# Transfers of 125 partitions issued as 112 and 13, and the initial state written after the node rows

**Profiler page.** The page is one execution under the profiler, slowest core; times in us unless marked ns, Lnnn a source line. Parts: engine busy times, 40 slices in busy tenths (PEclk is TensorE's granted clock), DMA queues, the critical chain, the costliest instruction groups (busy, mean ns, idle before and its releaser), DMA issues.

```text
span 3688.7 us, 60448 instructions
## 1 busy us (share of the span) xinstructions
PE 2658.8 (72%) x10478; PEld 1708.8 (46%) x10478; DVE 2643.1 (72%) x5850; ACT 1705.6 (46%) x4267; POOL 2193.6 (59%) x1786
## 2 busy tenths in 40 slices
PE   1367637777777777777777777777777777169998
PEld 1246414444444444444444444444444444168887
DVE  3373658778888888888888888888888888534545
ACT  0122245555555555555555555555555555024443
POOL 0010157777888888888888888888888888300000
PEclk9696757777777777777777777777777777559999
DMA  3331245555555555555555555555555555200000
GB/s 111 99 93 48 61 112 132 130 123 129 131 133 133 132 131 129 129 131 133 134 132 131 130 129 132 132 134 132 131 130 128 132 132 124 78 23 14 17 19 19
DMA packets 398586, 401.51 MB, mean 109 GB/s; under 512 B 200174, under 2 KB 331833, under 8 KB 398125
## 3 DMA queue, kind: packets, MB, share of 16 engines
q0 software_dynamic: 211200, 226.32, 25.8%
q1 hardware_dynamic: 187365, 174.97, 17.7%
HBM read 348.04 MB, written 50.44 MB: 108 GB/s over the span
## 4 chain that ended last, share of the span: by engine, by line
PE 39%; DVE 27%; issue 13%; ACT 7%; DMA 6%; SPq 5%; DVEq 2%; ACTq 0%; POOL 0%; POOLq 0%
PE bank L992 18%; DVE early L1509 7%; DVE shared L1582 6%; ACT early L1162 5%; PE encP L953 4%; DVE early L1503 4%; DMA window_table<-early 3%; PE hdP L1074 2%; PE bank L1074 2%; PE encP L1063 2%; PE bank L995 2%; PE hdP L1063 2%; SPq L497 2%; PE bank L984 2%; DVE early L1567 1%
## 5 line engine op out<-in xcount | busy, mean ns | idle before, releaser
L752 POOL DMA_INDIRECT shared<-node_table,src_g x1650 | 2117.6, 1283 | 550.5 <-issue 537.1
L992 PE MATMUL bank<-shared 125*128 125x264 f32 x3300 | 991.0, 450 | 136.6 <-DVE shared L1582 135.5
L1503 DVE TENSOR_TENSOR early<-early,hdP 125x528 f32<-125x528 f32 x880 | 585.4, 665 | 359.3 <-ACT early L1162 358.0
L992 PEld LDWEIGHTS bank<-shared 125*128 125x128 f32 x3300 | 682.1, 218 | 341.6 <-DVE shared L1582 227.5
L1162 ACT ACTIVATE early<-encP 125x528 f32<-125x528 f32 x880 | 506.4, 575 | 681.4 <-PE encP L953 679.8
L1509 DVE TENSOR_REDUCE early<-early 125x16 f32<-125x528 f32 x880 | 581.1, 660 | 0.0
L953 PE MATMUL encP<-WencP,xnT 21*125 21x264 bf16 x1650 | 449.8, 355 | 132.4 <-ACT early L1162 61.5
L1169 ACT ACTIVATE shared<-iota_w,xnT 125x128 f32<-125x128 f32 x1650 | 533.9, 388 | 0.0
L1582 DVE TENSOR_TENSOR shared<-shared 125x768 f32<-125x768 f32 x550 | 520.6, 947 | 0.5 <-ACT shared L1187 0.5
L957 PE MATMUL hdP<-xnT,MT_mem 126*125 126x264 bf16 x1650 | 455.9, 362 | 0.0
L953 PEld LDWEIGHTS encP<-WencP,xnT 21*125 21x125 bf16 x1650 | 189.9, 159 | 399.3 <-issue 215.8
(11 more groups left out here) (296 smaller groups left out, 3175.5 us busy)
## 6 DMA issues: line engine op xcount, KB each, us to landing
xnT<-loc_table SPq DMA_DIRECT2D x110, 461.4 KB
xnT<-window_table SPq DMA_DIRECT2D x550, 65.0 KB
shared<-node_table,src_g POOLq DMA_INDIRECT x1650
state_table<-early SPq DMA_DIRECT2D x110, 132.0 KB, 2.6
window_table<-early SPq DMA_DIRECT2D x50, 193.4 KB
state_table<-MT_mem SPq DMA_DIRECT2D x1, 6906.2 KB
early<-break_table SPq DMA_DIRECT2D x110, 62.5 KB
node_table<-early SPq DMA_DIRECT2D x50, 132.8 KB
```

The source lines that it names most:

```text
L752: po.indirect_dma_start(out=Gr[:, par, j, :], out_offset=None, in_=node_table, in_offset=bass.IndirectOffsetOnAxis(ap=src_g[:, par, j:j + ...
L992: mm = pe.matmul(sums[:, 0:HD], M[:, py, j, :], Gr[:, py, j, 0:HD], start=(j == 0), stop=False)
L1503: ve.tensor_tensor(pr[:, u % 2, 0:count, :], er[:, u % 2, 0:count, :], hdP[0:T, 2 * (u % 2):2 * (u % 2) + count, 0:HD], ALU.mult).then_inc ...
```

**Old kernel.**

- median of 3 runs: 3682.16 us (3679.58 to 3685.63)
- the profiled execution: 3690.54 us, its span 3688.7 us
- busy, of the span: PE 72%, VectorE 72%, GpSimd 59%, ScalarE 46%
- mean granted TensorE clock: 0.788
- DMA moved: 401.51 MB in 398,586 packets, mean 109 GB/s

**Task.**

```python
xn = _layernorm(x)
# graph attention: 8 heads of 32
h = (xn @ W.T).reshape(n, H, D)
alpha = (h[src] * a_src).sum(-1) + (h[dst] * a_dst).sum(-1)
alpha = alpha + jnp.sum(relu(edge_attr @ edge_W.T + edge_b).reshape(-1, H, D) * h[dst], axis=-1)
alpha = jnp.where(alpha >= 0, alpha, 0.2 * alpha)
ex = jnp.exp(alpha - segment_max(alpha, dst)[dst])
attn = ex / jnp.maximum(segment_sum(ex, dst)[dst], 1e-10)
gnn = segment_sum(h[src] * attn[..., None], dst).reshape(n, H * D) + bias
# linear attention over all nodes (softmax of k over the nodes), 4 heads of 32
mix = (q * scale) @ (softmax(k).T @ v) @ W_out + b_out
x = x + gnn + mix
# two experts of eight, chosen once from the mean of the normalised rows
x = x + _L0_ffn_ref(_layernorm(x))   # gelu(y W1 + b1) W2 + b2, weighted; layer norm of (that + y)
```

**Change tried.** Each transfer of 125 partitions becomes two, of partitions 0 to 111 and 112 to 124, each adding 16 to the same semaphore; every wait on it counts twice as much. This holds for the ten loads of x, the 50 stores to each node table, the initial state, the ten readbacks and the 50 stores of the output. The zero pad of `window_table` stays one transfer. The write of the initial state, which stood ahead of the pad and the node rows in SyncE's program, now stands behind the loop of the node rows.

```diff
+T16 = T // 16 * 16
+SPLIT = (slice(0, T16), slice(T16, T))
+SPLITS = len(SPLIT)
...
             for i in range(LOADS):
                 part = slice(i * PER_LOAD, (i + 1) * PER_LOAD)
-                sp.dma_start(X[:, part, :], x_tiles[:, part, :]).then_inc(s_xload[i], 16)
+                for rows in SPLIT:
+                    sp.dma_start(X[rows, part, :], x_tiles[rows, part, :]).then_inc(s_xload[i], 16)
...
-            sp.wait_ge(s_init, 2)
-            sp.dma_start(state_table.rearrange("(t p) c -> p t c", p=T),
-                         init_row[:, :].unsqueeze(1).broadcast_to([T, NT + 2, SR])).then_inc(s_initst, 16)
             sp.wait_ge(s_const, CONSTS)
             sp.dma_start(window_table[N:N + 2 * T, :].rearrange("(t p) c -> p t c", p=T),
                          zpad[:, :].unsqueeze(1).broadcast_to([T, 2, NP * HD])).then_inc(f_pad, 16)
...
                     sp.wait_ge(s_hrow, t + 3)
-                    sp.dma_start(node_table[bass.ds(t * T, T), :], hrow[:, par, :]).then_inc(s_hst[par], 16)
+                    for rows in SPLIT:
+                        sp.dma_start(node_rows[rows, :], hrow[rows, par, :]).then_inc(s_hst[par], 16)
                     sp.wait_ge(s_wv, 4 * t + 12)
-                    sp.dma_start(window_table[bass.ds(t * T, T), :],
-                                 wrow[:, par, :, :].rearrange("p n f -> p (n f)")).then_inc(f_wst[par], 16)
+                    for rows in SPLIT:
+                        sp.dma_start(window_rows[rows, :],
+                                     wrow[rows, par, :, :].rearrange("p n f -> p (n f)")).then_inc(f_wst[par], 16)
+
+            sp.wait_ge(s_init, 2)
+            for rows in SPLIT:
+                sp.dma_start(state_table.rearrange("(t p) c -> p t c", p=T)[rows, :, :],
+                             init_row[rows, :].unsqueeze(1).broadcast_to([rows.stop - rows.start, NT + 2, SR])
+                             ).then_inc(s_initst, 16)
...
-                    sp.dma_start(st[:, par, :, :], state_table[bass.ds(part * PER_LOAD * T, PER_LOAD * T), :]
-                                 .rearrange("(j p) c -> p j c", p=T)).then_inc(s_st[par], 16)
+                    state_rows = state_table[bass.ds(part * PER_LOAD * T, PER_LOAD * T), :].rearrange("(j p) c -> p j c", p=T)
+                    for rows in SPLIT:
+                        sp.dma_start(st[rows, par, :, :], state_rows[rows, :, :]).then_inc(s_st[par], 16)
...
-                    sp.dma_start(out[bass.ds(t * T, T), :], res[:, par, :]).then_inc(s_out[par], 16)
+                    out_rows = out[bass.ds(t * T, T), :]
+                    for rows in SPLIT:
+                        sp.dma_start(out_rows[rows, :], res[rows, par, :]).then_inc(s_out[par], 16)
...
                 if i is not None:
-                    ac.wait_ge(s_hst[par], 16 * i)
-                    ac.wait_ge(f_wst[par], 16 * i)
+                    ac.wait_ge(s_hst[par], 16 * SPLITS * i)
+                    ac.wait_ge(f_wst[par], 16 * SPLITS * i)
```

More of the change, by code:

```diff
@@ L502, in _ @@
                     t = 2 * i + par
+                    node_rows = node_table[bass.ds(t * T, T), :]
+                    window_rows = window_table[bass.ds(t * T, T), :]
                     sp.wait_ge(s_hrow, t + 3)
-                    sp.dma_start(node_table[bass.ds(t * T, T), :], hrow[:, par, :]).then_inc(s_hst[par], 16)
+                    for rows in SPLIT:
+                        sp.dma_start(node_rows[rows, :], hrow[rows, par, :]).then_inc(s_hst[par], 16)
                     sp.wait_ge(s_wv, 4 * t + 12)
-                    sp.dma_start(window_table[bass.ds(t * T, T), :],
-                                 wrow[:, par, :, :].rearrange("p n f -> p (n f)")).then_inc(f_wst[par], 16)
+                    for rows in SPLIT:
[6 more added lines that the diff above has]
+                             ).then_inc(s_initst, 16)
             def any_order():
@@ L552, in in_groups @@
                 for par in range(2):
-                    sp.wait_ge(f_wst[par], NT // 2 * 16)
+                    sp.wait_ge(f_wst[par], NT // 2 * 16 * SPLITS)
                 sp.wait_ge(f_pad, 16)
-                sp.wait_ge(s_initst, 16)
+                sp.wait_ge(s_initst, 16 * SPLITS)
                 sp.wait_ge(f_colv, COLV)
@@ L625, in _ @@
                     sp.wait_ge(s_res, t + 1)
-                    sp.dma_start(out[bass.ds(t * T, T), :], res[:, par, :]).then_inc(s_out[par], 16)
+                    out_rows = out[bass.ds(t * T, T), :]
+                    for rows in SPLIT:
+                        sp.dma_start(out_rows[rows, :], res[rows, par, :]).then_inc(s_out[par], 16)
             for par in range(2):
-                sp.wait_ge(s_out[par], NCH * 16)
+                sp.wait_ge(s_out[par], NCH * 16 * SPLITS)
         @block.gpsimd
@@ L724, in _ @@
             for par in range(2):
-                po.wait_ge(s_hst[par], NT // 2 * 16)
-            po.wait_ge(s_initst, 16)
+                po.wait_ge(s_hst[par], NT // 2 * 16 * SPLITS)
+            po.wait_ge(s_initst, 16 * SPLITS)
             def any_order():
@@ L900, in _ @@
             for par in range(2):
-                pe.wait_ge(f_wst[par], NT // 2 * 16)
-                pe.wait_ge(s_hst[par], NT // 2 * 16)
+                pe.wait_ge(f_wst[par], NT // 2 * 16 * SPLITS)
+                pe.wait_ge(s_hst[par], NT // 2 * 16 * SPLITS)
             pe.wait_ge(f_natd, NAT_STEPS)
@@ L1123, in _ @@
             for par in range(2):
-                ac.wait_ge(f_wst[par], NT // 2 * 16)
+                ac.wait_ge(f_wst[par], NT // 2 * 16 * SPLITS)
             with ac.Fori(0, NT // 10) as i:
@@ L1322, in _ @@
             for part in range(LOADS):
-                ve.wait_ge(s_xload[part], 16)
+                ve.wait_ge(s_xload[part], 16 * SPLITS)
                 part_stats(part, part)
@@ L1643, in did @@
                 ve.wait_ge(s, steps)
-            ve.wait_ge(s_initst, 16)
+            ve.wait_ge(s_initst, 16 * SPLITS)
             ve.wait_ge(f_pad, 16)
@@ L1709, in weight_sums @@
             def weight_sums(part, par, i):
-                ve.wait_ge(s_st[par], 16 * i + 16)
+                ve.wait_ge(s_st[par], 16 * SPLITS * i + 16 * SPLITS)
                 sums = st[:, par, :, 0:HD].rearrange("p j (h b) -> p j h b", h=H)
@@ L1831, in outputs @@
                     if not first:
-                        ve.wait_ge(s_out[half], 16 * c)
+                        ve.wait_ge(s_out[half], 16 * SPLITS * c)
                     ve.tensor_scalar(res[:, half, :], z[:, half, :], zmv[:, half, 0:1], zr[:, half:half + 1],
```

**Predicted.** The main loop, about 500 to 3160 us, holds none of the changed transfers, so the gain comes from the phases around it: 20 + 52 + 40 + 16 = 128 us, giving 3554 us, range 3528 to 3588.

**Effect.** New time over old: 0.9644, so faster.

The changed kernel takes 3552.23 us (median of 4 runs, 3550.3 to 3553.62) against 3681.82 us before: a ratio of 0.9644, 95% interval [0.9632, 0.9655], 3.6% faster. The forecast was 3554 us.

What follows compares the result with a forecast made beforehand.

Steps and rivals of the forecast that it cites:

- Loading of x: Front phase: 112 rows over all sixteen engines bring loading below VectorE's 2.5 us a part; the 71 us phase shrinks about 20.
- The stall before the first node row: Before the first node row at 127.8 us: writing the initial state behind the rows removes the stall, saving 52 us.
- The cause named: Before the first node row: the initial state's 6.9 MB occupies the queue, and moving its write behind the rows ends that.
- The row stage: Node-row loop, 128 to 315 us: landings fall from near 5 to 2.5 us, tiles from 3.7 to about 2.9; 40 us less.
- The moved write: Initial state's write after the node rows: 20 to 25 us on all engines, hidden in about 50 us before the index loads.
- its slow side: Split spreads nothing: the 64 us write outlasts its 50 us gap, added issues lengthen loops; about 3695 us, chance of slower 0.02.
- Readback: Reading the state back: ten parts at 6.1 us paced by the transfer; of VectorE's 37.1 us wait about 16 is removable.
- the output: Output stores at the end: the split saves nearly nothing, since all stores but the last are hidden.

**Why the prediction was right.**

**What made the kernel faster.** Of the 130 us saved (3681.8 to 3552.2 us), 118 come with the split of the transfers alone. A transfer of 125 partitions ran on about five of the sixteen DMA engines. The trace before shows a DMA share of 0.35 (5.6 of 16) at 110 GB/s while x loads. Issued as 112 and 13, the same rows reach a share of 0.86 and 183 GB/s over the first 34 us. Kernels that differ in the cut alone show that it is the spreading: cut at 100 the time is 3566.7 us, and cut at 96, where the second transfer has 29 rows, it is 3709.3 us, slower than unsplit (3685.2 us; one run each), with traffic seen to run at 23 GB/s for most of each part of x. So it is not enough that two transfers are in flight, and rows dealt evenly over all engines would have given the cut at 96 the time of the cut at 112. All of it agrees with engines in a number that divides the rows: 125 on 5, 112 on 16, 13 on 13, 100 on 10, 25 on 5, 96 on 16, 29 on 1. No view counts engines: these are the numbers that fit the shares and rates. The most loaded engine then has, if both transfers of a pair begin at the same engine, 25 of the 125 rows unsplit, 8 with 112 and 13, 15 with 100 and 25, and 35 with 96 and 29.

The Trainium skill states this rule in "DMA: Bandwidth & Descriptors", section "Why a DMA increments its semaphore by 16 and not by 1": a transfer uses the largest number of engines up to 16 that divides the slowest dimension (above 1) of both sides. The traces agree with it: a share of 0.35 for 125 rows, where 5 of 16 would be 0.31, and 23 GB/s for 29 rows against 121 GB/s for 125, a fifth. The order of the four kernels (uncut, cut at 112, 100 and 96) is the one that these loads give.

**Loading of x: forecast 20 us, measured 22.9.** The forecast was that loading falls below VectorE's own 2.5 us a part. It did: VectorE's waits for x are gone and its parts follow each other every 2.7 us, where they came every 5.3 us. Two of the 22.9 us are in the weight loads, which queue behind the first part of x: VectorE began its work at 19.7 us instead of 21.6.

**The stall before the first node row: forecast 52 us, measured 47.3 and another 8.4.** The forecast moved the initial state's write out of the way. The first row left 9.0 us after the statistics instead of 56.3. The initial state's tail had also lengthened the row stage by 8.4 us: with split and move but whole row stores that stage took 178.7 us, with neither 187.1. The forecast read its 52 us from stands of VectorE and TensorE of 54.7 and 55.3 us, which lasted until 141 us and later, 13 us beyond the first row's issue, so the term took in both pieces, and 55.7 us is what stands against it. The cause named was too narrow: the move is not needed for most of it. With the split alone and the write in its old place, the first row's issue began at 57.8 us all the same: the write, issued at 33.1 us, ran largely while VectorE still took statistics, and only its tail held that issue for 6.8 us. That kernel took 3565.6 us. With the move alone it took 3630.6 us. The two gains of 118 and 54 us overlap by about 42 and do not add to the 130 of both.

**The row stage: forecast 40 us, measured 37.0** with the stores put back whole (3592.2 us). ScalarE's waits for the window store, 114.1 us with whole stores, vanished. A tile takes 2.83 us (141.7 us for 50), forecast 2.9, and VectorE's chain of seven instructions now sets it. The forecast's 3.7 us a tile before was the stage with the initial state's tail in it; without that tail it is 3.57 us.

**The moved write: forecast hidden, and hidden.** It was estimated at 20 to 25 us and took about 29: near full DMA from 200.3 to about 221 us, at 312 GB/s, and then a tail until about 229 us. The step that failed is its cover. The forecast took the 50 us from the last row to the issue of the index loads for all the time that the write may take, and built its slow side on an unsplit write that outlasts them. Unsplit and moved, the write took 62 us and held the first index load for 12.7 us, and nothing was lost, because VectorE came to the indices 121 us after the last row. What counts is when the data are used, not when their load is issued.

**Readback: forecast 16 us, measured 16.0**, from 73.4 to 57.4 us, and the output saved next to nothing (1.4 us with the experts), as forecast.

The sum of the forecast terms is 128 us, of the measured ones (22.9, 47.3, 8.4, 37.0, 16.0) 131.6, and the medians differ by 129.6. That the total is this close is in part luck: loading and stall gave 2.9 and 3.7 us more than forecast, the row stores 3.0 us less.

**What to carry to other kernels.**

Before splitting a transfer, count the rows that the most loaded DMA engine gets: on this chip the transfers behaved as if spread over the largest number of engines up to 16 that divides their rows, so 125 rows cut at 112 leave 8 on one engine, cut at 100 leave 15, and cut at 96 leave 35, which is worse than 25 uncut. A DMA share that sits at a constant third while an engine waits for the transfer is the sign to look for. A long transfer ahead of short ones in one queue holds them back for what is left of it, here some 56 us; make it short first (118 us gained by the split alone, 54 by the move alone), then move it, and look for its cover at the instruction that uses what is queued behind it, not at the issue of that.

**What the runs showed that was not expected.**

The waiting is charged to an innocent line: the pad's issue of 387 KB held the queue for 64.2 us behind 6,500 rows of initial state, and for 0.30 us when only parts of x were ahead of it.

More engines did not give x in proportion. Five engines moved 121 GB/s from 20 to 34 us, 24 GB/s each; with 112 and 13 rows it was 231 GB/s, 14 each at sixteen, though a burst of 96 rows alone reached 392. The initial state's write, in the same split as x, went at about 306 GB/s but for its tail. Why alternating transfers of 112 and 13 rows read x more slowly than that was not tried; it cost nothing here, as VectorE paced the stage.

A cut that leaves 15 rows on the busiest engine was as good in the row stage as one that leaves 8 (142.1 and 141.7 us): ScalarE waited for a store in 13 of the 50 tiles, 20.9 us in all, but VectorE set the pace.
